# Mamba-2 layer with a mixture of experts: the tokens of 13 of 39 expert slots are transposed by small transfers and 32x32 squares on VectorE

## The chip, the cores and the metric

One Trainium2 chip, 8 cores, one launch. Each core computes one of the 8 batch rows (2048 tokens of width 1024) and shares nothing with the others. The metric is the device time of the slowest core in microseconds (us), the median of several runs.

## The reference, cut to what matters

```
x = L0_attn_x                                   # (8, 2048, 1024) f32
xn = layernorm(x)
attn: zxbcdt = xn @ in_proj_w                   # 1024 -> 4384: z 2048, xBC 2304, dt 32
      xBC = silu(causal 4-tap conv(xBC)); scan over time with 32 heads, state 64x128
      g = (y + D * x_part) * silu(z), RMS norm over 2048, @ out_proj_w   # 2048 -> 1024
ffn:  w, sel = top_k(xn @ gate_w.T, 2); softmax(w)
      out = sum over the 2 chosen experts of w * (xn @ expert_w[e].T)    # 8 experts, 1024 -> 1024
x = x + attn(xn) + ffn(xn)
```

## The kernel before

Each core works in four stages. Up to about 35 us the 16 chunks of 128 tokens are normalised and the normalised tokens are stored in HBM as `xnd` (bf16). Up to about 275 us TensorE projects (`x_proj`, `z_proj`) and VectorE applies the convolution. From about 276 to 437 us come the experts, the stage of this change. The rest is the chunked scan and the output projection.

For the experts, the tokens are sorted by expert and padded to **39 slots** of 128 tokens, each slot with one expert. A slot `s` passes through these steps:

- GpSimd (`slot_in`, L750) gathers 128 rows of `xnd` into the tile `XST[s % 3]` (128 tokens on the partitions x 1024 features). It waits until slot `s - 3` has left that tile.
- TensorE (`slot_transpose`, L1100) turns the tile with 8 transposes of 128x128 into PSUM (`PT`), and ScalarE (`slot_t_out`, L1376) copies it to `XTT[s % 2]`: features on the partitions, tokens along the row.
- TensorE (`slot_expert`, L1110) does 16 matmuls of 128x128 by 512 columns into one half of `PA` (`s % 2`). It waits for the copy (`st_ev`) and until VectorE has read that half for slot `s - 2` (`e_ev`).
- VectorE (`slot_out`, L1715) multiplies by the router's weight into `YST[s % 2]`, and SyncE (`slot_out`, L608) stores it in `ysd`.

Every engine's order is written out by hand, as one loop over `s`. In iteration `s` TensorE first transposes slot `s + 1` and then multiplies slot `s`. Other work shares these loops. Before its store in iteration `s`, SyncE loads 512 KB of the output projection's weights (`out_weights`, iterations up to 19), which ScalarE casts two iterations later (`out_weight`, up to iteration 21); SyncE waits for the cast of two loads before (`wo_cast`). In iterations 22 and 23 SyncE also issues two loads each of `XF` (`pair_x`), in 31 and 32 again. TensorE turns blocks of B after slots 17 and 20 and of x after slots 26, 27, 29 and 30. VectorE has a copy of B's (`b_out`) in iterations 16 and 19.

Expert weights lie in `WE[k]`, one tile for each of the 8 blocks of 128 features; feature `128 k + p` is on partition `p`.

Of the kernel before, what the change touches and what calls it, by code (L numbers as in the profile page):

```python
# [17 lines left out]
D = 1024  # L18
# [23 lines left out]
LATE_ROW_AT = [2, 5, 8, 11]  # L42
WOUT_AT = [s for s in range(20) if s not in LATE_ROW_AT]

# [50 lines left out]
def transpose_uses():  # L95
    r = Ring()
    for c in range(NCH):
        r.add(("xn", c))
    for n in range(NXU):
        if n == N_RANK:  # L100
            r.add(("rank", 0))
        if n == N_SEG:
            r.add(("seg", 0))
            r.add(("seg", 1))
        if n == IDS_AT[0]:
            r.add(("ids", 0))
# [22 lines left out]
    return r  # L129

# [23 lines left out]
def build_nc():  # L154
# [23 lines left out]
    with ExitStack() as top:  # L178
# [10 lines left out]
        wz_ld = [sem("wz_ld%d" % i) for i in range(2)]  # L189
        wq_ld = [sem("wq_ld%d" % i) for i in range(4)]  # L190
        we_ld = sem("we_ld")
# [36 lines left out]
        zero = sem("zero")  # L228
        mhalf = sem("mhalf")
# [8 lines left out]
        xs_ld = [sem("xs_ld%d" % i) for i in range(3)]  # L238
        e_mm = sem("e_mm")
# [27 lines left out]
        fin = sem("fin")  # L267
# [155 lines left out]

        def rooms(name, n, cols, dt, first=()):
# [52 lines left out]
        def read_out(key):  # L477
# [20 lines left out]
            return st_ev, i + 1  # L498
# [9 lines left out]
        def wt_of(ft):  # L508

            return ft % NWT, ft // NWT + 1  # L510

# [38 lines left out]
        def prog_sync(e):  # L550
# [62 lines left out]

            def pair_x(p, j):
# [43 lines left out]
            def last_out():  # L658
                c = NCH - 1
                b = c % NXC  # L660
                for j in range(2):
                    sl = slice(j * 512, j * 512 + 512)
                    e.wait_ge(fin, j + 1)
# [3 lines left out]
            for s in range(NSLOT):  # L667
                if s in WOUT_AT:
# [37 lines left out]
        def prog_gpsimd(e):  # L706
# [43 lines left out]
            def slot_in(s):  # L750
# [8 lines left out]
                if s >= 3:  # L759
                    e.wait_ge(st_tr, s - 2)  # L760
# [6 lines left out]
            e.memset(HALO[:], 0.0).then_inc(zero, 1)  # L767
            e.memset(MHALF[:], -0.5).then_inc(mhalf, 1)
            e.wait_ge(mhalf, 1)
# [137 lines left out]
        def prog_tensor(e):  # L907
# [192 lines left out]
            def slot_transpose(s):  # L1100
# [9 lines left out]
            def slot_expert(s):  # L1110
# [8 lines left out]
                e.wait_ge(st_ev, s + 1)  # L1119
# [154 lines left out]
        def prog_scalar(e):  # L1274
# [53 lines left out]
            e.wait_ge(zero, 1)  # L1328
# [47 lines left out]
            def slot_t_out(s):  # L1376
                e.wait_ge(st_tr, s + 1)
# [4 lines left out]
                e.copy(XTT[s % 2][:], tpb(("slot", s), True)  # L1382
                       ).then_inc(st_ev, 1)

# [38 lines left out]
            for s in range(NSLOT):  # L1423
                if s + 1 < NSLOT:
# [43 lines left out]
        def prog_vector(e):  # L1468
# [254 lines left out]

            def decay_x(c):
                e.wait_ge(sx_ev, 2 * c + 2)
                if c == 1:
                    e.wait_ge(st_tr, NSLOT)
# [55 lines left out]
            def residual(c, j):  # L1783
                b = c % NXC
                sl = slice(j * 512, j * 512 + 512)
                if j == 0:
                    e.wait_ge(rms, c + 1)
                    e.wait_ge(xc_ld[b], 16 * (c // NXC + 1))
                    if c >= NCH - NEAR:
                        e.wait_ge(u_add[b], 16 * (c // NXC + 1))  # L1790
                e.wait_ge(o_mm, 2 * c + j + 1)
                li = e.scalar_tensor_tensor(XC[b][:, sl], PZ[:, sl],  # L1792
                                            RMS[:, c:c + 1], XC[b][:, sl],
                                            ALU.mult, ALU.add)
                if c < NCH - 1:
                    li.then_inc(o_ev, 1)
                else:
                    li.then_inc(fin, 1)

            for s in range(NSLOT):  # L1800
# [4 lines left out]
                slot_out(s)  # L1805
                if s == 29:
# [91 lines left out]
def make_inputs(L0_attn_x, L0_attn_in_proj_w, L0_attn_conv_w, L0_attn_conv_b,  # L1898
# [9 lines left out]
    def tiles(w, n, f):  # L1908
# [20 lines left out]
        we=np.ascontiguousarray(we.reshape(NE, NK, 128, D).transpose(0, 2, 1, 3)  # L1929
                                .reshape(NE, 128, NK * D)),  # L1930
# [10 lines left out]
```

## Time and profile before

| | |
|---|---|
| median of 3 runs | 622.82 us (622.45 to 623.66) |
| the profiled execution, device time | 622.24 us |
| its span on the slowest core (core 3) | 620.7 us |
| spans of the 8 cores | 617.7 to 620.7 us |
| TensorE matmul busy | 594.1 us (96%) |
| VectorE busy | 411.5 us (66%) |
| ScalarE busy | 387.4 us (62%) |
| GpSimd busy | 187.6 us (30%) |
| issued by SyncE (q1) | 80.0 MB, 38.9% of the 16 DMA engines' time |
| issued by GpSimd (q0) | 54.9 MB, 47.8% |

How to read it: the span runs from the first to the last instruction of the slowest core. Matmuls are pipelined and their ends are modelled, so the time between the starts of two groups tells more than a duration. DMA-issuing instructions of SyncE, and those of ScalarE, aren't counted as busy; they show in the timeline with `q` behind the engine's name. PE is TensorE, PEld its weight loads, DVE VectorE, ACT ScalarE, POOL GpSimd, SP SyncE.

### The profile page before, as it was taken

To read this page: it belongs to the slowest core of one execution; us is meant where nothing else is said; L and a number is where in the kernel's file an instruction comes from. 1 tells how busy PE (TensorE), PEld (TensorE's weight loads), DVE (VectorE), ACT (ScalarE), POOL (GpSimd) and SP (SyncE) were. 2 spreads that over 40 slices of the span, in tenths; PEclk is the share of its full clock that TensorE was granted. 3 is DMA by queue.
4 is the path that set the end of the run, shared out by engine and by line. 5 is a ranking of instruction groups with operands and counts; after the bars stand their busy time and mean duration, and the time that the engine had idled before them with its cause. 6 is when DMAs were issued, how large, how long until landed. Compare 5 with 4: busy or idle time off the path is not lost.

```text
span 620.7 us, 12417 instructions; the slowest of 8 cores (617.7 to 620.7 us)
## 1 busy us (share of the span) xinstructions
PE 594.1 (96%) x3686; PEld 304.6 (49%) x3686; DVE 411.5 (66%) x473; ACT 387.4 (62%) x504; POOL 187.6 (30%) x279
## 2 busy tenths in 40 slices
PE   1799999999999999999999999999899999999997
PEld 1765444444444444445555555555345545545543
DVE  3683587886999997723343332446787887888873
ACT  2465676848666687753444433335598888888853
POOL 4366323121131032023222122210363444343422
PEclk9999999999999999999999999999989999999999
DMA  8989999999999999858878865381699999998846
GB/s 190 291 274 147 185 196 202 212 200 198 204 195 198 188 193 196 205 153 247 229 239 267 254 188 160 118 238 70 188 297 323 307 330 286 268 273 241 271 120 204
DMA packets 72382, 135.68 MB, mean 219 GB/s; under 512 B 7232, under 2 KB 30016, under 8 KB 72320
## 3 DMA queue, kind: packets, MB, share of 16 engines
q0 software_dynamic: 23888, 54.88, 47.8%
q1 hardware_dynamic: 48432, 80.00, 38.9%
q8 instruction: 35, 0.57, 0.4%
q14 instruction: 27, 0.22, 0.1%
HBM read 112.66 MB, written 39.58 MB: 245 GB/s over the span
## 4 chain that ended last, share of the span: by engine, by line
PE 73%; DMA 7%; DVE 7%; ACT 4%; issue 4%; POOL 2%; DVEq 2%; ACTq 0%; POOLq 0%; SPq 0%
PE PA L1130 22%; PE PZ L1201 17%; PE PA L944 10%; PE PZ L967 8%; DVE ACC L1485 4%; DMA sxd<-SXF 4%; DMA WZ<-wz 3%; PE PT L1105 3%; PE PT L1186 2%; PE PT L1173 2%; PE PT L1096 2%; PE PT L1175 2%; PE PA L1155 2%; DVEq L1484 1%; ACT ACC L1299 1%
## 5 line engine op out<-in xcount | busy, mean ns | idle before, releaser
L1485 DVE SCALAR_TENSOR_TENSOR ACC<-XB,CF,ACC 128x1024 f32<-128x1024 bf16 x108 | 137.7, 1283 | 37.2 <-ACT ACC L1299 31.1
L1130 PE MATMUL PA<-WE,XTT 128*128 x624 | 141.3, 379 | 0.2 <-issue 0.2
L944 PE MATMUL PA<-XN,WT 128*128 128x512 bf16 x576 | 130.2, 379 | 0.8 <-ACT ACC L1299 0.8
L1201 PE MATMUL PZ<-WOUT,GTT 128*128 128x512 bf16 x512 | 121.3, 381 | 1.2 <-DVE XC L1792 1.2
L1719 DVE TENSOR_SCALAR YST<-PA,WSL 128x1024 bf16<-128x1024 f32 x39 | 50.1, 1284 | 106.3 <-PE PA L1130 106.3
L967 PE MATMUL PZ<-WZ,XN 128*128 128x512 bf16 x480 | 111.7, 379 | 0.7 <-ACT ZST L1317 0.6
L1382 ACT COPY XTT<-PT 128x1024 bf16<-128x1024 bf16 x39 | 39.5, 1012 | 88.6 <-PE PT L1105 88.6
L1130 PEld LDWEIGHTS PA<-WE,XTT 128*128 128x128 bf16 x624 | 59.6, 98 | 65.0 <-issue 0.6
L944 PEld LDWEIGHTS PA<-XN,WT 128*128 128x128 bf16 x576 | 56.1, 98 | 68.1 <-issue 2.1
L761 POOL DMA_INDIRECT XST<-xnd,IDX x39 | 37.2, 954 | 133.4 <-PE PT L1105 96.2
L1201 PEld LDWEIGHTS PZ<-WOUT,GTT 128*128 128x128 bf16 x512 | 49.0, 98 | 56.6 <-issue 3.2
L967 PEld LDWEIGHTS PZ<-WZ,XN 128*128 128x128 bf16 x480 | 45.8, 98 | 54.9 <-issue 1.8
L728 POOL DMA_DIRECT2D WE<-we x64 | 34.5, 547 | 75.6 <-PE PA L944 33.0
L1309 ACT ACTIVATE SXF<-ACC 128x1024 bf16<-128x1024 f32 x32 | 34.0, 1062 | 37.0 <-DVE ACC L1485 27.1
L1397 ACT CAST YG<-PT 128x512 bf16<-128x512 f32 x64 | 35.6, 589 | 14.7 <-PE PT L1175 14.7
L1299 ACT ACTIVATE ACC<-PA,CF 128x1024 f32<-128x1024 f32 x36 | 43.9, 1219 | 0.0
L1752 DVE TENSOR_TENSOR YG<-YG,EC 128x1024 bf16<-128x1024 bf16 x32 | 22.0, 688 | 23.6 <-ACT YG L1397 23.6
L1404 ACT COPY GTT<-PT 128x1024 bf16<-128x1024 bf16 x32 | 30.7, 1007 | 10.8 <-PE PT L1186 10.8
L1389 ACT COPY SX<-PT 128x1024 bf16<-128x1024 bf16 x32 | 31.1, 1015 | 9.0 <-PE PT L1096 7.4
L1745 DVE TENSOR_TENSOR PA<-PA,WST 128x1024 f32<-128x1024 f32 x30 | 35.5, 1224 | 1.6 <-PE PA L1155 1.5
L1296 ACT CAST XB<-PA 128x1024 bf16<-128x1024 f32 x36 | 36.6, 1015 | 0.0
L869 POOL TENSOR_SCALAR RMS<-SS 128x1 f32<-128x1 f32 x16 | 4.4, 277 | 99.8 <-ACT SQJ L1415 99.8
(160 smaller groups left out, 716.8 us busy)
## 6 DMA issues: line engine op xcount, KB each, us to landing
WE<-we POOLq DMA_DIRECT2D x64, 256.0 KB
ysd<-YST SPq DMA_DIRECT2D x39, 256.0 KB
XR<-x SPq DMA_DIRECT2D x16, 512.0 KB, 21.1
sxd<-SXF SPq DMA_DIRECT2D x32, 256.0 KB, 13.8
WOS<-wo SPq DMA_DIRECT2D x16, 512.0 KB
XF<-sxd SPq DMA_DIRECT2D x32, 256.0 KB
SZ<-szd SPq DMA_DIRECT2D x16, 512.0 KB
XC<-x SPq DMA_DIRECT2D x16, 512.0 KB, 9.6
```

Of the source, the lines that this page charges most:

```text
L761: e.indirect_dma_start(out=XST[s % 3][:], out_offset=None, in_=xnd, in_offset=bass.IndirectOffsetOnAxis(ap=IDX[:, s:s + 1], axis=0)).then_ ...
L944: li = e.matmul(PA[:, (n % 2) * 1024 + j * 512: (n % 2) * 1024 + (j + 1) * 512], WT[b][:, k * 128:(k + 1) * 128], XN[:, k * L + half * D + ...
L967: li = e.matmul(z_bank(u), XN[:, k * L + c * 128:k * L + (c + 1) * 128], rhs, start=(k == 0), stop=(k == NK - 1))
L1130: li = e.matmul(PA[:, (s % 2) * 1024 + j * 512: (s % 2) * 1024 + (j + 1) * 512], XTT[s % 2][:, k * 128:(k + 1) * 128], WE[k][:, bass.ds(fi ...
L1201: li = e.matmul(PZ[:, j * 512:(j + 1) * 512], GTT[c % 2][:, k * 128:(k + 1) * 128], WOUT[:, k * D + j * 512: k * D + (j + 1) * 512], start ...
L1296: e.copy(XB[b][:, 4:1028], ps).then_inc(xb_ev, 1)
L1299: e.activation(ACC[b][:], ps, AF.Identity, scale=CF[:, C_CW + ft * 4:C_CW + ft * 4 + 1], bias=CF[:, C_CB + ft:C_CB + ft + 1]).then_inc(acc ...
L1382: e.copy(XTT[s % 2][:], tpb(("slot", s), True)).then_inc(st_ev, 1)
L1397: e.copy(YG[c % 2][:, q * 512:(q + 1) * 512], tpb(("y", 4 * c + i))).then_inc(yb_ev, 1)
L1485: li = e.scalar_tensor_tensor(ACC[b][:], XB[b][:, 4 - t:1028 - t], CF[:, C_CW + ft * 4 + t:C_CW + ft * 4 + t + 1], ACC[b][:], ALU.mult, AL ...
L1719: e.tensor_scalar(YST[s % 2][:], PA[:, (s % 2) * 1024:(s % 2 + 1) * 1024], WSL[:, s:s + 1], None, ALU.mult).then_inc(e_ev, 1)
L1745: e.tensor_tensor(sl, sl, mid(WST[:, c * NH:(c + 1) * NH], 32, NH), ALU.mult).then_inc(s_dec, 1)
```

## The change

`TURN` lists slots 18 to 30. For these 13 slots TensorE's 8 transposes and ScalarE's copy are left out. In their place:

- 16 transfers move the gathered tile into a tile of squares, `XSQ`: each takes 32 tokens (partitions) x 256 features and puts them on other 32 partitions. SyncE issues 8 of them and ScalarE 8 (two functions `squares`, in iteration `s` for slot `s + 2`). They wait for the gather and, from the third turned slot on, until the tile of squares is free (`turned`).
- VectorE (`turn`) waits for all 16 (`sq_ld`) and turns the tile with one instruction in 32x32 squares from `XSQ` to `XTT`. It stands behind `slot_out(s)`, for slot `s + 2`. It reads with a step of 8 elements and writes without a gap.
- TensorE's matmuls of a turned slot wait for `turned`; GpSimd's gather of slot `s + 3` waits for `sq_ld` of slot `s`, not for the transposes.

For all 39 slots the features are dealt to partitions otherwise: feature `8 p + k` is on partition `p` in block `k`. The host lays out `we` so, with the same shape of the loads, and the remaining 26 slots' transposes read `XST` with a step of 8 elements. A few semaphores are merged (`zero` and `mhalf`, `fin` and `o_ev`, `wz_ld[0]` and `wq_ld[0]`).

```diff
+TURN = list(range(18, 31))
...
     for s in range(NSLOT):
-        r.add(("slot", s))
+        if s not in TURN:
+            r.add(("slot", s))
...
+        XSQ = [at("XSQ%d" % i, D, BF16, off) for i, off in enumerate(
+            [early[4], early[5], XNO + 14 * 2048, XNO + 15 * 2048])]
...
+        def in_squares(s):
+
+
+            i = TURN.index(s)
+            return XSQ[i % 2 + (2 if s < 18 else 0)], sq_ld[i % 2], 256 * (i // 2 + 1)
...
+            def squares(s):
+                i = TURN.index(s)
+                sq, landed, n = in_squares(s)
+                e.wait_ge(xs_ld[s % 3], 16 * (s // 3 + 1))
+                if i >= 2:
+                    e.wait_ge(turned, i - 1)
+                for a in (0, 1):
+                    for g in range(4):
+                        e.dma_start(out=sq[32 * a:32 * a + 32,
+                                           256 * g:256 * g + 256],
+                                    in_=XST[s % 3][32 * g:32 * g + 32,
+                                                   256 * a:256 * a + 256]
+                                    ).then_inc(landed, 16)
...
             for s in range(NSLOT):
+                if s + 2 in TURN:
+                    squares(s + 2)
                 if s in WOUT_AT:
                     out_weights(WOUT_AT.index(s))
...
-                if s >= 3:
-                    e.wait_ge(st_tr, s - 2)
+                if s - 3 in TURN:
+                    sq, landed, n = in_squares(s - 3)
+                    e.wait_ge(landed, n)
+                elif s >= 3:
+                    e.wait_ge(st_tr, tensor_turned(s - 3))
...
                     li = e.transpose(dst[:, k * 128:(k + 1) * 128],
-                                     XST[s % 3][:, k * 128:(k + 1) * 128],
+                                     XST[s % 3][:, bass.ds(k, 128, NK)],
                                      ident)
...
-                e.wait_ge(st_ev, s + 1)
+                if s in TURN:
+                    e.wait_ge(turned, TURN.index(s) + 1)
+                else:
+                    e.wait_ge(st_ev, tensor_turned(s))
...
             for s in range(NSLOT):
                 if s + 1 < NSLOT:
-                    slot_transpose(s + 1)
+                    if s + 1 not in TURN:
+                        slot_transpose(s + 1)
...
+                if s in (18, 19):
+                    e.wait_ge(e_mm, NCH)
+                for a in (2, 3):
...
             for s in range(NSLOT):
-                if s + 1 < NSLOT:
+                if s + 2 in TURN:
+                    squares(s + 2)
+                if s + 1 < NSLOT and s + 1 not in TURN:
                     slot_t_out(s + 1)
...
+            def turn(s):
+                sq, landed, n = in_squares(s)
+                e.wait_ge(landed, n)
+                e.wait_ge(e_mm, s - 1)
+                e.transpose(
+                    XTT[s % 2][:].rearrange("p (k g i) -> p k g i", k=NK, g=4),
+                    sq[:].rearrange("p (g j k) -> p k g j", g=4, k=NK)
+                ).then_inc(turned, 1)
...
                 slot_out(s)
+                if s + 2 in TURN:
+                    turn(s + 2)
...
-        we=np.ascontiguousarray(we.reshape(NE, NK, 128, D).transpose(0, 2, 1, 3)
-                                .reshape(NE, 128, NK * D)),
+        we=np.ascontiguousarray(we.reshape(NE, 128, NK * D)),
```

How this moves instructions is shown at three places. **SyncE's queue**, iterations 17 to 19 before (each: the load of output weights, then the store of the slot):

```order
L605 DMA WOS_177<-wo 128x1024 [waits wo_cast]
L611 DMA ysd<-YST_173 128x1024 [waits e_ev]
L605 DMA WOS_176<-wo 128x1024 [waits wo_cast]
L611 DMA ysd<-YST_172 128x1024 [waits e_ev]
L605 DMA WOS_177<-wo 128x1024 [waits wo_cast]
L611 DMA ysd<-YST_173 128x1024 [waits e_ev]
```

and iterations 18 and 19 of the changed kernel (L640 the squares, L623 the loads of output weights, L629 the store):

```order
L640 DMA XSQ_178<-XST_158 32x256 [waits xs_ld2,turned]
L640 DMA XSQ_178<-XST_158 32x256 x7
L623 DMA WOS_176<-wo 128x1024 [waits wo_cast]
L629 DMA ysd<-YST_172 128x1024 [waits e_ev]
L640 DMA XSQ_179<-XST_156 32x256 [waits xs_ld0,turned]
L640 DMA XSQ_179<-XST_156 32x256 x7
L623 DMA WOS_177<-wo 128x1024 [waits wo_cast]
L629 DMA ysd<-YST_173 128x1024 [waits e_ev]
```

In each iteration 8 issues of 32 x 256 elements now stand ahead of the load and the store, the first with the waits.

**ScalarE's queue**, iterations 18 to 20 before (L1382 the copy of the transposed tokens, L1372 the cast of output weights):

```order
L1382 COPY XTT_169<-PT 128x1024 [waits st_tr,e_mm]
L1372 ACTIVATE WOUT<-WOS_176,CF 128x1024 [waits wo_ld0]
L1382 COPY XTT_168<-PT 128x1024 [waits st_tr,e_mm]
L1372 ACTIVATE WOUT<-WOS_177,CF 128x1024 [waits wo_ld1]
L1382 COPY XTT_169<-PT 128x1024 [waits st_tr,e_mm]
```

and iterations 18 and 19 of the changed kernel (L1436 the squares, L1413 the cast):

```order
L1436 DMA XSQ_178<-XST_158 32x256 [waits xs_ld2,turned]
L1436 DMA XSQ_178<-XST_158 32x256 x7
L1413 ACTIVATE WOUT<-WOS_176,CF 128x1024 [waits wo_ld0]
L1436 DMA XSQ_179<-XST_156 32x256 [waits xs_ld0,turned]
L1436 DMA XSQ_179<-XST_156 32x256 x7
L1413 ACTIVATE WOUT<-WOS_177,CF 128x1024 [waits wo_ld1]
```

The copies are gone, and 8 issues stand ahead of each cast.

**VectorE's queue**, iterations 17 to 20 before (L1719 the weighting of a slot's result, L1712 the copy of B's block):

```order
L1719 TENSOR_SCALAR YST_173<-PA,WSL 128x1024 [waits e_mm,ys_st1]
L1719 TENSOR_SCALAR YST_172<-PA,WSL 128x1024 [waits e_mm,ys_st0]
L1712 COPY BTM<-PT 128x1024 [waits bt_tr]
L1719 TENSOR_SCALAR YST_173<-PA,WSL 128x1024 [waits e_mm,ys_st1]
L1719 TENSOR_SCALAR YST_172<-PA,WSL 128x1024 [waits e_mm,ys_st0]
```

and iterations 18 to 20 of the changed kernel (L1778 the weighting, L1771 the copy of B's block, L1787 the turn):

```order
L1778 TENSOR_SCALAR YST_172<-PA,WSL 128x1024 [waits e_mm,ys_st0]
L1787 STREAM_TRANSPOSE XTT_168<-XSQ_178 128x1024 [waits sq_ld0,e_mm]
L1771 COPY BTM<-PT 128x1024 [waits bt_tr]
L1778 TENSOR_SCALAR YST_173<-PA,WSL 128x1024 [waits e_mm,ys_st1]
L1787 STREAM_TRANSPOSE XTT_169<-XSQ_179 128x1024 [waits sq_ld1,e_mm]
L1778 TENSOR_SCALAR YST_172<-PA,WSL 128x1024 [waits e_mm,ys_st0]
L1787 STREAM_TRANSPOSE XTT_168<-XSQ_178 128x1024 [waits sq_ld0,e_mm]
```

Behind each weighting stands the turn of the slot after next.

## Rows read from the trace of the kernel before

**Rows 1.** Spans and clocks of the cores; the stretches are core 3: busy time (instructions), clock, DMA.

```profile
core 3: 620.7 us, clock 0.997
...
340.00:404.00 64.00, 63.82 (x419) 33.87 (x417) 22.45 (x19) 26.13 (x26) 15.06 (x16) 1.00 0.59 185
...
344.00:352.00 8.00, 8.00 (x56) 4.23 (x54) 2.77 (x3) 4.12 (x4) 1.88 (x2) 1.00 0.78 246
...
382.00:402.00 20.00, 20.00 (x135) 10.76 (x134) 7.02 (x6) 6.96 (x8) 4.14 (x5) 1.00 0.41 133
```

**Rows 2.** The chain of waits at one slot; then the token transposes from 340 to 402 us.

```profile
347.64 0.45 PE PT L1105 x8
348.09 3.45 PE PA L1130 x16
...
L1105 PE MATMUL PT<-CB,XST x120: 219/219/219, 343.6 to 401.3; 128*128 128x128 bf16 x120
```

**Rows 3.** Groups by line: line, engine, operation, count | busy us, mean ns | idle and releasers.

```profile
L1719 DVE TENSOR_SCALAR YST<-PA,WSL 128x1024 bf16<-128x1024 f32 x39 | 50.1, 1284 | 106.3 <-PE PA L1130 106.3
...
L1628 DVE TENSOR_TENSOR HOTP<-OFFS,CB 128x1024 bf16<-128x1024 f32 x4 | 4.9, 1226 | 0.3
...
L1712 DVE COPY BTM<-PT 128x1024 bf16<-128x1024 bf16 x2 | 1.4, 682 | 0.0
```

**Rows 4.** The timeline across one slot: start us, us, engine, line, operation [idle before].

```profile
347.27 0.65 PEld L1105 LDWEIGHTS PT<-CB,XST 128*128 128x128 bf16 x8
...
347.82 1.28 DVE L1719 TENSOR_SCALAR YST<-PA,WSL 128x1024 bf16<-128x1024 f32 x1 [2.62 <-PE PA L1130]
347.87 3.18 PEld L1130 LDWEIGHTS PA<-WE,XTT 128*128 128x128 bf16 x16
347.93 3.62 PE L1130 MATMUL PA<-WE,XTT 128*128 x16
348.24 1.01 ACT L1382 COPY XTT<-PT 128x1024 bf16<-128x1024 bf16 x1 [1.84 <-PE PT L1105]
349.04 0.94 POOL L761 DMA_INDIRECT XST<-xnd,IDX  x1 [3.16 <-PE PT L1105]
349.15 1.15 ACT L1372 ACTIVATE WOUT<-WOS,CF 128x1024 bf16<-128x1024 f32 x1
349.18 0.32 SPq L611 DMA_DIRECT2D ysd<-YST  x1
350.37 0.33 SPq L605 DMA_DIRECT2D WOS<-wo  x1
```

**Rows 5.** The timeline of SyncE's queue: DMA issues.

```profile
472.33 0.51 SPq L641 DMA_DIRECT2D SZ<-szd  x1
472.88 0.43 SPq L627 DMA_DIRECT2D XF<-sxd  x1
...
402.61 0.32 SPq L611 DMA_DIRECT2D ysd<-YST  x1
403.02 1.00 SPq L627 DMA_DIRECT2D XF<-sxd  x2
```

**Rows 6.** The last store and one busy store: timeline, waits, DMA queues.

```profile
618.23 0.33 SPq L664 DMA_DIRECT2D out<-XC  x1
...
SPq L703 <- DMA out<-XC: 1.5, 1, 1.5
...
DMA  8899981000000000000000005899972000000000
...
436.90 0.32 SPq L611 DMA_DIRECT2D ysd<-YST  x1
...
439.96 1.41 POOL L842 DMA_INDIRECT U<-ysd,PU  x1 [8.18 <-DMA ysd<-YST]
```

**Rows 7.** DMA packets and queues from 366 to 371 us.

```profile
DMA packets 1348, 1.26 MB, mean 253 GB/s; under 512 B 70, under 2 KB 1047, under 8 KB 1347
...
q1 hardware_dynamic: 1266, 0.98, 59.0%
```

More of the change, by code:

```diff
@@ L42 @@
 LATE_ROW_AT = [2, 5, 8, 11]
+TURN = list(range(18, 31))
+N_TURN_EARLY = sum(s < 18 for s in TURN)
 WOUT_AT = [s for s in range(20) if s not in LATE_ROW_AT]
@@ L129, in transpose_uses, with tensor_turned @@
     return r
+def tensor_turned(s):
+    return sum(v not in TURN for v in range(s + 1))
 def halves(c):
@@ L188, in build_nc @@
         wt_ld = [sem("wt_ld%d" % i) for i in range(NWT)]
-        wz_ld = [sem("wz_ld%d" % i) for i in range(2)]
         wq_ld = [sem("wq_ld%d" % i) for i in range(4)]
+        wz_ld = [wq_ld[0], sem("wz_ld1")]
         we_ld = sem("we_ld")
@@ L227, in build_nc @@
         route = sem("route")
-        zero = sem("zero")
-        mhalf = sem("mhalf")
+        fills = sem("fills")
         xnd_st = sem("xnd_st")
@@ L238, in build_nc @@
         xs_ld = [sem("xs_ld%d" % i) for i in range(3)]
+        sq_ld = [sem("sq_ld%d" % i) for i in range(2)]
+        turned = sem("turned")
         e_mm = sem("e_mm")
@@ L497, in read_out @@
                 return yt_ev, i + 1
-            return st_ev, i + 1
+            return st_ev, tensor_turned(i)
         tp_order = list(tp.of)
@@ L765, in slot_in @@
                 ).then_inc(xs_ld[s % 3], 16)
-            e.memset(HALO[:], 0.0).then_inc(zero, 1)
-            e.memset(MHALF[:], -0.5).then_inc(mhalf, 1)
-            e.wait_ge(mhalf, 1)
+            e.memset(HALO[:], 0.0).then_inc(fills, 1)
+            e.memset(MHALF[:], -0.5).then_inc(fills, 1)
+            e.wait_ge(fills, 2)
             def store_z(u):
@@ L1376, in slot_t_out @@
             def slot_t_out(s):
-                e.wait_ge(st_tr, s + 1)
+                e.wait_ge(st_tr, tensor_turned(s))
                 if s < 2:
@@ L1383, in slot_t_out, with squares @@
                        ).then_inc(st_ev, 1)
+            def squares(s):
+                i = TURN.index(s)
+                sq, landed, n = in_squares(s)
+                e.wait_ge(xs_ld[s % 3], 16 * (s // 3 + 1))
+                if i >= 2:
+                    e.wait_ge(turned, i - 1)
+                if s in (18, 19):
+                    e.wait_ge(e_mm, NCH)
+                for a in (2, 3):
+                    for g in range(4):
+                        e.dma_start(out=sq[32 * a:32 * a + 32,
+                                           256 * g:256 * g + 256],
+                                    in_=XST[s % 3][32 * g:32 * g + 32,
+                                                   256 * a:256 * a + 256]
+                                    ).then_inc(landed, 16)
             def sx_out(c, h):
@@ L1722, in slot_out @@
                                 ).then_inc(e_ev, 1)
+            def turn(s):
+                sq, landed, n = in_squares(s)
+                e.wait_ge(landed, n)
[4 more added lines that the diff above has]
+                ).then_inc(turned, 1)
             def decay_x(c):
@@ L1726, in decay_x @@
                 if c == 1:
[L1727 removed]
+                    e.wait_ge(st_tr, tensor_turned(NSLOT - 1))
                 if c >= 2:
@@ L1791, in residual @@
                 e.wait_ge(o_mm, 2 * c + j + 1)
[L1792 to L1798, printed above, removed]
+                e.scalar_tensor_tensor(XC[b][:, sl], PZ[:, sl],
+                                       RMS[:, c:c + 1], XC[b][:, sl],
+                                       ALU.mult, ALU.add).then_inc(o_ev, 1)
             for s in range(NSLOT):
```

5 lines of the change are left out of this document (2 added, 3 removed).

## The prediction

> **What bounds the kernel now.** I first read the spans of the cores and the stretches [rows 1]: core 3 sets the time, its span lies within 3 us of the others', the granted clock was 1.00 in the expert stage (2.4 GHz), and from 340 to 404 us TensorE was busy for 63.8 of 64.0 us, while VectorE had 22.5 and ScalarE 26.1. So the stage is TensorE's. The chain of waits [rows 2] says the same: it stays on TensorE and alternates between 0.45 us of token transposes and 3.45 us of matmuls, 3.90 us for a slot without extra work. The transposes of 15 slots (x120) lie between 343.6 and 401.3 us; those of slots 18 to 30 are 13 of them. The timeline of a slot [rows 4] shows that the other engines are early: VectorE sat idle for 2.62 us before the weighting, ScalarE 1.84 us before the copy, and SyncE issues two DMAs in a slot.
>
> **What goes.** 13 x 0.45 = 5.85 us of transposes, all on the chain [rows 2]. ScalarE's copy of 1.01 us [rows 4] frees time that nobody waits for. If the new path kept up, the profiled execution's device time of 622.24 us would become 616.4. The median of the runs shown is 622.82, 0.58 higher, so 617.0 against that. What counts is whether a turned slot is ready every 3.45 us.
>
> **What comes, priced singly.**
> - *One issue of a square, d.* No row shows one of 32 rows. Issues with one piece per partition take 0.32 to 0.33 us [rows 4, 5], with four pieces 0.43, and 0.04 to 0.09 us pass between two [rows 5]. Down that slope (128 pieces 0.32, 512 pieces 0.43) 32 pieces are 0.29, with a gap of 0.05 to 0.06 about 0.35. Bounds: 0.15 (an estimate: half of the shortest row, as a quarter of the partitions might cost less than the slope says) and 0.50 (two issues in 1.00 us, [rows 5]). I take **0.35**, so 2.80 for eight. ScalarE's queue has no row; I take the same.
> - *From the last issue to the landing, l.* The last store of 256 KB was issued at 618.23, and SyncE waited for it 1.5 us after the issue's 0.33 [rows 6]. In the strip of that answer (616 to 621 us, slices of 0.125 us) it moves data for seven slices, 0.9 us; a sixteenth of the bytes leaves 0.66 us, the lower bound. The busy store of 436.90 had landed when GpSimd began at 439.96: 2.7 us, the upper bound. I take **1.0**: nearer to the quiet one, as from 382 to 402 us the DMA engines are busy 0.41 of the time, but in 344 to 352 us 0.78 [rows 1].
> - *The turn.* Not in the trace. A VectorE operation over 1024 columns takes 1.23 us at one element a cycle and 0.68 at two [rows 3]. I take **1.23**, with 0.68 and 2.33 (a second pass at the rows' slope) as ends.
> - *The step of 8 elements in the other 26 slots' transposes.* Eight weight loads of 98 ns take 0.65 us under matmuls [rows 4]. I take nothing; it can't gain, and at worst all 208 loads come onto the path, 208 x 0.098 = 20 us.
>
> The Trainium skill, Advanced Engine Details and Errata, section SBUF Cachelines, says that SBUF is read in lines of 16 bytes, that at least two accesses to a line are needed for full speed, and that a new line at each access costs extra. A step of 8 bf16 is 16 bytes, so by this rule both readers are slowed; that would be rival 4.
>
> **The loop that sets the pace.** In SyncE's order the squares of slot v + 3 stand behind the store of slot v. So: end of slot v's matmuls to the weighting 0.34, the weighting 1.28, to the store's issue 0.08 [rows 4], the issue with its gap 0.41 [rows 5], eight squares 2.80, landing 1.00, wake-up 0.08, turn 1.23, wake-up 0.08 to the start of slot v + 3. Sum **7.30 us**. Slots v + 1 and v + 2 run meanwhile, so this is 3.65 us for a slot: 0.20 above 3.45, 0.25 below today's 3.90. SyncE's own work, 2.80 + 0.41 = 3.21, would fit. I charge 0.20 to the 7 slots without other hindrance: **1.4 us**.
>
> **What else stands in those queues.** ScalarE casts output weights (1.15, [rows 4]) in iterations 17 to 21, each behind eight squares: 2.80 + 1.15 = 3.95 a slot, 0.50 too much, 2.5 us over five. One cast (1.15) is covered, since slots 18 and 19 find both tiles of squares free. That leaves **1.35 us**, and nothing if the queue issues while the engine casts. SyncE's load of output weights waits for that cast (in [rows 4] it goes out 1.19 us after the store) and so passes the lateness on to its store. In iterations 22 and 23 SyncE issues two loads of XF, 1.00 us [rows 5]; on a loop of two slots I charge half, **1.0 us** for both (0 to 2).
>
> **What is hidden.** GpSimd's gather now waits for a landing some 1.4 us before slot s starts, in place of transposes 3.45 us before. The tile is wanted when SyncE comes to the squares of slot s + 3, 3.45 + 2.1 us after that start. The gather needs 0.94 [rows 4] and, at the upper bound, 2.7: over 3 us to spare. If it weren't there, SyncE's whole block would shift by the lack. VectorE does 1.28 + 1.23 = 2.51 in 3.45. The PSUM ring loses 13 users, and the merged semaphores are waited for where TensorE, VectorE and SyncE waited for the same events before; I charge nothing.
>
> **Sum.** -5.85 + 1.4 + 1.35 + 1.0 = -2.1 us: 620.1 against the profiled execution, **620.7** against the median. About 0.2% (1.25 us) is what a measurement can tell here from no change, so this is faster.
>
> **Rivals.**
> 1. *The transfers keep up.* With 2.40 for eight squares or a shorter landing the loop falls under 6.90 and all 5.85 us come: **617.0**. For it: SyncE's cost per piece is small. Against: a quarter of the rows did not visibly make any issue cheap.
> 2. *The loop merely replaces the transposes.* With the store's whole 1.5 us as landing it is 7.80, 3.90 a slot: **622.8**. The Trainium skill, DMA: Bandwidth & Descriptors, section Anatomy of one DMA, gives a fixed cost of about 2.0 us a transfer (on GpSimd's path), whatever its size; from 0.35 of issue that leaves 1.65, a loop of 7.95 and, as an estimate, 623.9. The last store's 1.83 us in all, data included, speaks against so much.
> 3. *Slower: squares late in full rings.* In 366 to 371 us q1 took 59.0% of 16 x 5 us for 1266 packets, mostly 512-byte ones, 37 ns each [rows 7]. 512 pieces of 512 bytes for each slot are 1.2 us on every DMA engine, beside 0.78 x 3.90 = 3.0 us that slots 18 to 21 already use [rows 1]: 4.2 in 3.45. XF follows in 22 and 23. If landing takes 1.8 us in 8 slots (2.7 less the 0.9 of its own bytes) and d is 0.40, the loop is 8.50, 4.25 a slot, +2.8; the other five at 3.85 give -0.25: **625.4**. It decides once 8 d + l passes 4.30 (3.80 in my sum). The place is SyncE's queue; slots 18 to 25 would show it.
> 4. *Slower: the step of 16 bytes.* A turn of 2.33 us makes the loop 8.40, 4.20 a slot, 13 x 0.30 = +3.9: **626.7**; weight loads slowed with it come on top. For it: no row reads with such a step. Against: weight loads have slack under the matmuls, VectorE 0.9 us a slot.
>
> That the change doesn't do what it says can be left out: the order shows 13 transposes gone and 13 turns in.
>
> **Chances.** My forecast 0.35, with a range of its own from 618.8 to 621.9 (0.32 faster, 0.03 within 0.2%); rival 1 0.17; rival 2 0.17 (0.14 within 0.2%, 0.03 slower); rival 3 0.21; rival 4 0.10. Faster 0.49, within 0.2% 0.17, slower 0.34. The range runs from 616.6, just under rival 1, to 627.4, past rivals 3 and 4 at their prices; the worse halves of both, about 0.12, stay outside.
>
> **What would show it.** In the profile after: no idle time of TensorE before unturned slots; starts of turned slots 3.6 to 4.0 us apart, closer in 26 to 30 than in 19 to 24; TensorE's waits there released by the turn, and the turn's by transfers, not by the weighting; ScalarE's cast behind eight issues. d, l and the turn can be read directly: 0.35, 1.0, 1.23. I am wrong if TensorE is idle elsewhere, if the turned slots are limited by VectorE or by the gather, or if transposes of the other slots take over 0.45 us.

## The result, and the profile after

The changed kernel takes **656.63 us** (median of 4 runs, 656.13 to 660.23), the kernel before beside it 623.24 (4 runs, 622.45 to 624.79): a ratio of **1.0556, 95% interval 1.0529 to 1.0584**. It is 33.4 us slower; forecast were 2.1 us faster, in a range that ended 4.6 us above the median.

The profiled execution's span is 654.4 us on core 5, the other cores lie between 650.7 and 653.6, so this is no matter of one core. Stretches of core 5 (columns as in [rows 1]):

```profile
279.00:345.00 66.00, 66.00 (x417) 35.71 (x416) 23.52 (x21) 25.77 (x25) 17.42 (x20) 1.00 0.82 248
345.00:430.00 85.00, 60.10 (x260) 25.92 (x258) 43.24 (x28) 12.77 (x12) 13.23 (x14) 0.88 0.55 159
430.00:465.00 35.00, 35.00 (x218) 18.69 (x218) 15.61 (x15) 12.91 (x16) 4.80 (x4) 0.95 0.47 146
```

The loss is where the turned slots are. From 345 to 430 us TensorE is idle for 24.9 us, and its granted clock in this stretch is lower: 0.88, where [rows 1] had 1.00. The weighting of slot 16 starts at 345.75 and that of slot 31 at 439.18, 93.4 us apart; before they were 61.2 apart (343.92 and 405.15). That is 32.2 of the 33.4 us. The intervals up to slot 30 are 4.8 to 8.0 us, where 3.6 to 4.0 were forecast; the last, up to the unturned slot 31, is 3.95. The 13 that end with a turned slot add up to 81.5 us, before to 53.4. That is 28.1 of the 32.2; the other 4.1 are the interval before them, slot 17's.

Lines of the page's groups, with the issues as their own lines of the trace show them (min/median/max in ns):

```profile
L1170 PE MATMUL PA<-WE,XTT 128*128 x624 | 152.2, 399 | 21.0 <-DVE XTT L1787 17.9
L1787 DVE STREAM_TRANSPOSE XTT<-XSQ 128x1024 bf16<-128x1024 bf16 x13 | 26.0, 1996 | 37.7 <-DMA XSQ<-XST 37.7
```

```profile
L640 SPq DMA_DIRECT2D XSQ<-XST x104: 507/576/1515, 343.1 to 423.5; - x104
L1436 ACTq DMA_DIRECT2D XSQ<-XST x104: 514/598/1757, 341.3 to 421.4; - x104
```

TensorE waits for the turn, and all 13 turns wait for squares, as the forecast's chain has it. But one issue takes 0.51 to 0.60 us (least and median). The same 624 matmuls took 141.3 us before (379 ns each), now 152.2: 10.9 us go to the lower clock. SyncE's queue in the timeline (start us, us):

```profile
356.45 4.97 SPq L640 DMA_DIRECT2D XSQ<-XST  x8
361.51 0.51 SPq L623 DMA_DIRECT2D WOS<-wo  x1
362.12 0.38 SPq L629 DMA_DIRECT2D ysd<-YST  x1
362.65 5.14 SPq L640 DMA_DIRECT2D XSQ<-XST  x8
367.89 0.52 SPq L623 DMA_DIRECT2D WOS<-wo  x1
368.50 0.39 SPq L629 DMA_DIRECT2D ysd<-YST  x1
369.08 6.17 SPq L640 DMA_DIRECT2D XSQ<-XST  x8
```

There is hardly a gap in this stretch of the queue: each block of eight starts when the store before it is out, 6.20 and 6.43 us after the last block. SyncE does one slot's issues in 4.97 + 0.51 + 0.38 us and the gaps, and TensorE needs 3.45. The chain of waits shows the same (its shares by line, then start us, us, what):

```profile
by line: SPq L640 36.6%; PE PA L1170 22.3%; DMA XSQ<-XST 9.0%; issue 8.1%; DVE XTT L1787 6.0%; ACTq L1436 5.7%; SPq L629 3.4%; DVE YST L1778 2.6%; SPq L659 2.0%; SPq L623 1.4%; ACT WOUT L1413 1.1%; PE PT L1142 1.0%; PE PT L1215 0.2%; SPq L6
...
406.35 2.53 DMA XSQ<-XST
409.04 2.00 DVE XTT L1787
411.04 0.69 issue
411.73 5.44 PE PA L1170 x16
417.34 1.30 DVE YST L1778
```

Between 340 and 440 us the largest part is the issuing of squares. After it come the landing, the turn, and a group of matmuls that takes 5.44 us after 1.85 us of idling, in place of 3.45 [rows 2].

Two more losses are at unturned work. ScalarE's queue, and TensorE at the same place:

```profile
341.27 5.44 ACTq L1436 DMA_DIRECT2D XSQ<-XST  x8
346.86 1.01 ACT L1423 COPY XTT<-PT 128x1024 bf16<-128x1024 bf16 x1 [6.92 <-issue]
```

```profile
348.57 8.42 PE L1170 MATMUL PA<-WE,XTT 128*128 x32 [2.99 <-ACT XTT L1423]
...
399.08 0.99 PE L1133 MATMUL PT<-CB,XF 128*128 128x128 bf16 x8 [3.95 <-DMA XF<-sxd]
```

The copy of slot 17, which is not turned, stood behind the eight issues for slot 18, and TensorE waited 2.99 us for it. At 399.08 it had waited 3.95 us for XF.

### The profile page after: what moved, and what is told of

Same layout as the page of the kernel before. It is cut to its first block, busy times and chain, and to the rows that moved or that the text cites. A ratio compares the mean times of both kernels' runs of the same rounds, so it can differ in the third digit from the quotient of the medians.

```text
span 654.4 us, 12441 instructions; the slowest of 8 cores (650.7 to 654.4 us)
## 1 busy us (share of the span) xinstructions
PE 601.7 (92%) x3582; PEld 303.8 (46%) x3582; DVE 436.3 (67%) x486; ACT 374.8 (57%) x491; POOL 189.4 (29%) x279
## 4 chain that ended last, share of the span: by engine, by line
PE 62%; DVE 8%; DMA 7%; SPq 7%; issue 5%; ACT 4%; DVEq 3%; POOL 2%; ACTq 1%; POOLq 0%
PE PZ L1241 16%; PE PA L1170 15%; PE PA L981 10%; PE PZ L1004 8%; SPq L640 6%; DMA sxd<-SXF 4%; DVE ACC L1544 4%; DMA WZ<-wz 2%; PE PT L1213 2%; PE PT L1226 2%; PE PT L1215 2%; PE PT L1133 2%; PE PT L1142 2%; PE PA L1195 1%; DMA XSQ<-XST 1%
## 5 line engine op out<-in xcount | busy, mean ns | idle before, releaser
L1170 PE MATMUL PA<-WE,XTT 128*128 x624 | 152.2, 399 | 21.0 <-DVE XTT L1787 17.9
L1170 PEld LDWEIGHTS PA<-WE,XTT 128*128 128x128 bf16 x624 | 62.5, 102 | 97.8 <-issue 40.1
L1778 DVE TENSOR_SCALAR YST<-PA,WSL 128x1024 bf16<-128x1024 f32 x39 | 49.7, 1274 | 77.0 <-PE PA L1170 77.0
L1423 ACT COPY XTT<-PT 128x1024 bf16<-128x1024 bf16 x26 | 26.3, 1012 | 70.1 <-PE PT L1142 63.1
L1787 DVE STREAM_TRANSPOSE XTT<-XSQ 128x1024 bf16<-128x1024 bf16 x13 | 26.0, 1996 | 37.7 <-DMA XSQ<-XST 37.7
L1461 ACT COPY GTT<-PT 128x1024 bf16<-128x1024 bf16 x32 | 30.7, 1008 | 10.9 <-PE PT L1226 10.8
```

What stands on the lines that cost most here:

```text
L1170: li = e.matmul(PA[:, (s % 2) * 1024 + j * 512: (s % 2) * 1024 + (j + 1) * 512], XTT[s % 2][:, k * 128:(k + 1) * 128], WE[k][:, bass.ds(fi ...
L1778: e.tensor_scalar(YST[s % 2][:], PA[:, (s % 2) * 1024:(s % 2 + 1) * 1024], WSL[:, s:s + 1], None, ALU.mult).then_inc(e_ev, 1)
```

## The experiments

The first runs are about two theories. *Rate*: the eight issues of a slot fill SyncE's queue. *Loop*: the sequence of store, issues, landing, turn, matmuls and weighting, two slots long, is too long. With measured prices both give nearly the same: the queue 8 x 0.62 + 0.61 = 5.6 us a slot (6.2 with a load of output weights), the loop 0.34 + 1.28 + 0.08 + 0.61 + 8 x 0.62 + 2.1 + 0.08 + 2.00 + 0.08 = 11.5, 5.8 a slot. Experiments without an interval are single runs. The sum of intervals named is always from the weighting of slot 16 to that of slot 31 (61.2 before, 93.4 changed). One more kernel, x1_sync_half, was to leave ScalarE's half of the squares out; it gave no result, and y4_sync_all asks its question.

### Is it the turn, or the step?

**x2_dense_turn**: the turn reads its squares without a step; the features come out in another order, so part of the rearrangement is left out.

```diff
-                    sq[:].rearrange("p (g j k) -> p k g j", g=4, k=NK)
+                    sq[:].rearrange("p (k g j) -> p k g j", g=4, k=NK)
```

> The turn reads its squares without a step, so that the features land in another order; nothing else is changed. The turn took 2.00 us. Theory step (a step of 16 bytes slows the read): it falls to 1.15 to 1.30. Theory turn (turning costs 2 us in any case): it stays at 1.9 to 2.1. For the time: if the loop through SyncE's queue sets the pace (two slots are about 0.34 + 1.28 + 0.5 + 5.0 + landing + turn), 0.75 us less in the loop gives 0.3 to 0.4 a slot, 4 to 6 us in all; if only the queue's own work sets it, under 2 us.

660.29 us against 625.9 before. The turn became 0.75 us shorter (2.00 to 1.25), and the time did not:

```profile
L1787 DVE STREAM_TRANSPOSE XTT<-XSQ x13: 1245/1245/1246, 354.1 to 433.4; 128x1024 bf16<-128x1024 bf16 x13
```

So the step of 16 bytes costs VectorE 0.75 us, and nobody waits for just that.

**x4_no_turn**: no slot is turned; what is left is the new layout, in which the transposes of all 39 slots read with a step of 8 elements.

```diff
-TURN = list(range(18, 31))
+TURN = []
```

> Turns no slot: all 39 are transposed by TensorE, with the step of 8 elements in what it reads, so the change is there without its turned slots. Theory step (the weight loads of 146 ns, up from 98, come partly onto the path, 0.49 to 0.50 us a slot in place of 0.45): 39 x 0.045 = 1.8 us slower than before, 1.0028 to 1.0032. Rival (the difference between the two traces is noise): 1.000 within its interval. Nothing of the 33 us stays in either case, with the granted clock back at 0.99 to 1.00.

627.67 us (10 runs), ratio 1.0029 [1.0008, 1.0049]. Its line for the slots' weight loads:

```profile
L1142 PEld LDWEIGHTS PT<-CB,XST 128*128 128x128 bf16 x312 | 25.7, 147 | 7.4
```

A load took 147 ns in place of 98, and slots were 3.94 to 3.95 us apart in place of 3.90. 39 x 0.045 = 1.8 us is the price of the layout; for the 26 slots of the change it is 1.2.

### What makes an issue long?

**x3_every_other**: every second slot is turned, which halves the work of the queues.

```diff
-TURN = list(range(18, 31))
+TURN = list(range(18, 31, 2))
```

> Turns only the 7 slots 18, 20, ..., 30. The transfers' issue work per pair of slots, 5.0 us and two stores, fits into the 7.4 us that a pair then takes. Theory rate (the queues' work sets the pace): all of it hides, 7 x 0.45 is won less about 1.5 for the slower strided transposes, 621 to 623 us. Theory loop (squares of slot v + 2 start 2.2 us after slot v starts, behind the store of slot v - 1; then 5.0 of issues, 1 to 2 of landing, 2.1 of turn): 10.3 to 11.3 us from one turned slot's start to the next's, in place of 7.8, so 638 to 648 us.

651.08 us, sum of intervals 86.0: worse than either theory. In SyncE's queue there are gaps now:

```profile
358.55 0.32 SPq L629 DMA_DIRECT2D ysd<-YST  x1
358.96 4.84 SPq L640 DMA_DIRECT2D XSQ<-XST  x8
363.90 0.51 SPq L623 DMA_DIRECT2D WOS<-wo  x1
364.51 0.38 SPq L629 DMA_DIRECT2D ysd<-YST  x1
364.98 0.47 SPq L623 DMA_DIRECT2D WOS<-wo  x1
368.97 0.32 SPq L629 DMA_DIRECT2D ysd<-YST  x1
```

From one store ahead of squares, at 358.55, to the next, at 368.97, pass 10.4 us for two slots: eight issues, a landing, the turn, and the weighting behind the turn on VectorE. Rate does not bind here, and the loop does. (TensorE also waited 3.47 us for the copy of slot 17 and 5.25 us for XF; neither theory had these in it.) ScalarE's eight issues began only at 363.02, so SyncE's eight had its queue as good as alone and still took 4.84 us: the length is no quarrel between the two queues.

**y4_sync_all**: SyncE issues all 16, ScalarE none.

```diff
-                for a in (0, 1):
+                for a in range(4):
...
-                if s + 2 in TURN:
-                    squares(s + 2)
                 if s + 1 < NSLOT and s + 1 not in TURN:
```

> SyncE issues all 16 squares of a turned slot, ScalarE none; the result is that of the changed kernel. Theory contention (two queues at once slow each other's issues from 0.32 to 0.58): with one queue an issue is 0.32 to 0.35, 16 are 6.2 us with gaps, as much as the changed kernel's 8 with a store and a load, and the time stays near 655. Theory fixed cost (0.5 to 0.6 whatever the other queue does): 16 are 9.8 us, a turned slot takes 10.5 to 11, 13 x 4.4 us more: 705 to 720 us.

722.72 us against 621.68: with an idle partner an issue is as long as ever (median 591 ns), and the loss is 101 us in place of 33, a little over the 705 to 720 us expected.

```profile
356.46 10.03 SPq L640 DMA_DIRECT2D XSQ<-XST  x16
366.59 0.53 SPq L623 DMA_DIRECT2D WOS<-wo  x1
367.22 0.38 SPq L629 DMA_DIRECT2D ysd<-YST  x1
```

**y2_hbm_source**: the same pieces, read from fixed rows of `xnd` in HBM, not from the gathered tile; the output leaves out the gather of those slots. **y3_wide**: 16 issues of 128 partitions x 64 elements from the tile in SBUF; it leaves out the rearrangement.

```diff
-                                    in_=XST[s % 3][32 * g:32 * g + 32,
-                                                   256 * a:256 * a + 256]
+                                    in_=xnd[32 * g:32 * g + 32,
+                                            256 * a:256 * a + 256]
```

```diff
-                    for g in range(4):
...
+                for j in range(8):
+                    e.dma_start(out=sq[:, 64 * j:64 * j + 64],
+                                in_=XST[s % 3][:, 64 * j:64 * j + 64]
```

> The 16 transfers of a turned slot read their 32 x 256 pieces from fixed rows of the tokens in HBM, not from the gathered tile (other tokens' data); number, shape, queues and waits stay. Theory SBUF source (both ends in SBUF cost 0.25 us more to issue): issues fall to about 0.32, and the time to 620 to 632 us. Theory shape (32 partitions, or a destination that starts at a partition other than 0, costs it): they stay at 0.50 to 0.60 and the time at 650 to 660.

> The same 16 issues a turned slot, SBUF to SBUF, but each 128 partitions x 64 features within the same partitions (no exchange, so the data are not transposed rightly; 2048 pieces of 128 bytes a slot, not 512 of 512 bytes). Theory shape (32 partitions cost more to issue than 128): issues fall to about 0.32. Theory SBUF source: they stay at 0.50 to 0.60. Four times the pieces load the DMA engines more, so the time may stay over 645 us either way; what is read is the duration of an issue.

649.23 and 658.7 us against 621.68. The first lies just outside the times of both theories (620 to 632 and 650 to 660). SyncE's issues, first y2_hbm_source:

```profile
L640 SPq DMA_DIRECT2D XSQ<-xnd x104: 308/419/2038, 339.9 to 416.1; - x104
```

then y3_wide:

```profile
L639 SPq DMA_DIRECT2D XSQ<-XST x104: 465/602/1902, 342.5 to 427.3; - x104
```

The number of partitions (32 or 128) does not matter, the source does: from HBM an issue takes 0.31 to 0.42 us, from SBUF to SBUF 0.5 to 0.6 (least and median). Every issue in the trace of before had HBM on one side. It is not the source alone: a block of eight from HBM takes some 3.6 us, 0.46 from start to start, still more than the 0.35 forecast. And with issues at this price the kernel is still 27.6 us slower, with a sum of intervals of 89.3. Its SyncE queue has gaps:

```profile
359.57 0.34 SPq L629 DMA_DIRECT2D ysd<-YST  x1
360.06 3.63 SPq L640 DMA_DIRECT2D XSQ<-xnd  x8
363.79 0.37 SPq L623 DMA_DIRECT2D WOS<-wo  x1
366.81 0.34 SPq L629 DMA_DIRECT2D ysd<-YST  x1
```

From 364.16 to 366.81 SyncE has nothing to issue. So the loop binds here: from SyncE's last issue to the turn pass 3.0 us in the median, where the changed kernel has 2.1. A cheaper issue out of HBM, with its longer landing, takes away little.

**w2_all_tiny**: 16 issues a slot, but from the third turned slot on each moves 32 x 32 elements; that data is left out.

```diff
+                w = 256 if i < 2 else 32
...
-                                           256 * g:256 * g + 256],
+                                           256 * g:256 * g + w],
```

> The changed kernel with its sixteen issues a slot, but from the third turned slot on each moves 32 x 32 elements (2 KB) in place of 32 x 256. It leaves out that data. Theory issue (SyncE's and ScalarE's eight issues of 0.62 us set the pace, whatever they move): 1.040 to 1.056, turned slots still over 5.5 us apart. Theory bytes (full rings make the issues and the landings long): under 1.025, issues under 0.45 us.

657.88 us (4 runs), ratio 1.0540 [1.0515, 1.0566], issues 507/575 ns: an eighth of the bytes changes nothing beyond the intervals. The cost is by the issue, not by the byte.

### Rate or loop?

**z3_all_deep**: the change with a third tile of squares; the squares of slot s + 3, not s + 2, are issued in iteration s.

```diff
-            return XSQ[i % 2 + (2 if s < 18 else 0)], sq_ld[i % 2], 256 * (i // 2 + 1)
+            return XSQ[i % 3], sq_ld[i % 3], 256 * (i // 3 + 1) + 16 * (i % 3 == 2)
...
-                if s + 2 in TURN:
-                    squares(s + 2)
+                for v in TURN:
+                    if max(16, v - 3) == s:
+                        squares(v)
```

> The whole change with its sixteen transfers a slot, and the same third tile and lead of three slots. Theory queue (SyncE's eight issues of 0.62 us plus the store and the loads of output weights and XF fill its queue): it can't deliver a slot in less than 5.6 us, 6.2 to 6.7 with the loads, so 13 slots cost 22 to 32 us over the 3.9 of before: 1.030 to 1.050. Theory loop (latency behind the store is the bound): 1.000 to 1.010.

657.82 us (4 runs), ratio 1.0548 [1.0520, 1.0576]: a slot more of lead gives nothing, as SyncE's queue stays full. The ratio lies a little above what I had expected of a full queue (1.030 to 1.050). From its first square to the end of its last SyncE needs 81.5 us for the 13 slots (343.95 to 425.48), in the changed kernel 81.0 (343.13 to 424.16). TensorE's waits have moved: 8.99 us for the copy of slot 17, which now stands behind 16 issues on ScalarE, 8.81 for XF, and only 3.7 for turns. From VectorE's timeline, a wait that the change did not have:

```profile
374.27 1.28 DVE L1780 TENSOR_SCALAR YST<-PA,WSL 128x1024 bf16<-128x1024 f32 x1 [1.00 <-DMA ysd<-YST]
```

The weighting waits for the store of two slots before, which is queued behind squares. So **rate binds when all slots are turned, and the loop binds when every second one is** or when an issue is cheaper (y2_hbm_source); taking away one leaves the other.

### And with few issues?

**y1_four_issues**: two issues on either queue, each 32 x 1024 elements on the same partitions; the same bytes, without the rearrangement.

```diff
-                    for g in range(4):
...
+                    e.dma_start(out=sq[32 * a:32 * a + 32, :],
+                                in_=XST[s % 3][32 * a:32 * a + 32, :]
+                                ).then_inc(landed, 16)
```

> Each turned slot's 16 transfers become 4 (2 on each queue), each 32 partitions x 1024 features within the same partitions: the same bytes, but no exchange between the partitions, so the turned slots' data are not transposed rightly. All waits stay, and the turn stays at 2.00 us. Theory issue work (the two queues' issuing sets the pace): an issue still takes 0.5 to 0.6 us, a queue has 1.2 us a slot, the loop through SyncE's queue is 0.34 + 1.28 + 0.1 + 0.5 + 1.2 + 1.2 + 0.1 + 2.0 + 0.1 = 6.8 us for two slots, just under 6.9, and nearly all of the 5.85 us is won: 0.992 to 0.997 of before, with the slower strided transposes of 26 slots (1.2 us) taken off. Theory bytes or turn (the moved bytes or VectorE's 3.3 us a slot set the pace): the turned slots stay 5 us and more apart, over 640 us.

631.67 us (4 runs), ratio 1.0163 [1.0142, 1.0184], sum of intervals 71.8. Most of the loss goes, but no gain comes: my expectation missed. The next four kernels look for the rest. **z1_four_deep** is this one with the lead of z3_all_deep, **z4_four_deep_dense** has the dense turn besides, **z2_four_late** turns slots 24 to 30 alone:

```diff
-TURN = list(range(18, 31))
+TURN = list(range(24, 31))
```

> Four transfers a slot, and a third tile of squares: the transfers of slot s + 3, not s + 2, are issued in iteration s. It leaves out the rearrangement of the squares. In y1_four_issues TensorE still waited, though SyncE's queue had room. Theory A (the loop of store, issues, landing and turn for two slots, with landings of 2 to 4 us, is what is left): one slot more of lead hides it, no turn waits for a transfer except the first, and the time is 0.992 to 0.997 of before (-5.85 + 1.8 of the weight loads' step = -4 us). Theory B (transfers and output weights crowd each other in the DMA rings in slots 18 to 24, and the lead doesn't help as the output weights come late instead): 1.008 to 1.018, as in y1_four_issues.

> z1_four_deep with a turn that reads its squares without a step (1.25 us in place of 2.00; the features come out in another order, so it leaves out part of the rearrangement). If VectorE's time mattered in the chain, it is over 0.3% faster than z1_four_deep; if the turn is covered by the lead, the two agree within 0.2%.

> y1_four_issues (four transfers a slot, no rearrangement), but only slots 24 to 30 turned, where SyncE loads no output weights and no XF. Theory A (the loop): the loop of about 0.34 + 1.28 + 0.08 + 0.41 + 1.24 + 2.1 + 0.08 + 2.00 + 0.08 = 7.6 us for two slots is 3.8 a slot, no gain: 1.000 to 1.004. Theory B (crowded rings): with them quiet the landings are short, 7 x 0.45 = 3.1 us are won less 1.8 of the weight loads' step: 0.996 to 0.999.

Ratios 1.0151 [1.0125, 1.0177], 1.0127 [1.0108, 1.0146] and 1.0093 [1.0062, 1.0124]. The first is theory B's number, the last is above both, and the dense turn makes no difference beyond the intervals. The trace of z1_four_deep shows that the loss now comes in lumps, at the start and at XF:

```profile
347.09 9.65 PE L1168 MATMUL PA<-WE,XTT 128*128 x32 [4.15 <-ACT XTT L1421]
...
384.69 0.61 PE L1131 MATMUL PT<-CB,XF 128*128 128x128 bf16 x8 [3.32 <-DMA XF<-sxd]
385.56 5.54 PE L1168 MATMUL PA<-WE,XTT 128*128 x16 [0.27 <-issue]
```

Each lump is a wait and then matmuls at a lower clock: the granted clock was 0.50 from 347 to 352 us and 0.67 from 385.5 to 390.6.

**w1_four_tiny** moves 32 x 64 elements from the third turned slot on; **w3_tiny_ordered** also puts ScalarE's squares behind its copy and has the dense turn; **w5_xf_early** also issues XF one iteration earlier. All leave out the data not moved.

```diff
                 if s + 1 < NSLOT and s + 1 not in TURN:
                     slot_t_out(s + 1)
+                if s + 2 in TURN:
+                    squares(s + 2)
```

```diff
-                if 22 <= s < 24:
-                    pair_x(0, 2 * s - 44)
-                    pair_x(0, 2 * s - 43)
+                if 21 <= s < 23:
+                    pair_x(0, 2 * s - 42)
+                    pair_x(0, 2 * s - 41)
```

> y1_four_issues, but from the third turned slot on each of the four transfers moves 32 x 64 elements (4 KB) in place of 32 x 1024: 11 of the 13 tiles of squares are hardly filled. It leaves out that data and the rearrangement. Theory bytes (the rest of the loss with few issues comes from 256 KB more a slot in the DMA rings, ahead of squares, output weights and XF): 0.995 to 1.003. Theory fixed (each landing takes its 2 us and more however small): 1.012 to 1.018, as in y1_four_issues.

> w1_four_tiny, with two more hindrances taken out: ScalarE's transfers stand behind its copy of slot s + 1 and not ahead of it, and the turn reads without a step. Left are four small issues a slot and the step of the weight loads. If these were all there is to the loss, 13 x 0.45 less 1.8 us come out: 0.992 to 0.996, and turned slots 3.45 us apart. If it stays above 1.000, the loop of store, issue, landing and turn itself is too long, also with quiet rings.

> w3_tiny_ordered, with the four loads of XF issued one iteration earlier, in 21 and 22. It leaves out the same data. In w3_tiny_ordered turned slots were 3.45 to 3.9 us apart, but two lumps remained: +5.9 us at slots 18 and 19 (the first squares landed 6.95 us after their issue) and +3.6 us at slot 25, where TensorE waited 2.00 us for XF and then ran a group of matmuls in 5.45 us. Theory lumps (XF is just in time before, and late once the slots ahead of it run at 3.45): the second lump goes, 3 us less, 1.000 to 1.003. Theory other (TensorE waits there for something else): 1.005 to 1.008, with the wait put down to another releaser.

Ratios 1.0091 [1.0065, 1.0117], 1.0064 [1.0037, 1.0090] and 1.0046 [1.0030, 1.0062]. The bytes are worth 0.7% of y1_four_issues' 1.6%, but even this much lighter path wins nothing. The three kernels lie between or above the numbers of both theories, so neither alone is the rest. In w3_tiny_ordered six turned slots have the interval shorter by 0.44 to 0.45 us than before, as hoped (3.45 to 3.46, and 3.90 where B or x is turned as well); but the first squares, issued at 341.21, land after 6.95 us, and XF is late by 2.00. Its chain there:

```profile
341.21 0.61 SPq L640
...
341.87 6.95 DMA XSQ<-XST
...
351.01 6.33 PE PA L1168 x16
```

In w5_xf_early no core's TensorE waits for XF any more, so the wait came from where XF's loads stood. That the time gains by it is not shown: the intervals of the two ratios overlap, and 1.0046 lies 0.16% above what I had expected. Two of its spans, of eight from 618.2 to 626.7 us:

```profile
core 3: 626.7 us, clock 0.992
...
core 6: 618.2 us, clock 0.997
```

Seven cores end between 618.2 and 621.5, like those of the kernel before (617.7 to 620.7), one at 626.7. On that one TensorE waited 3.25 us for a turn at 381.65 and then took 6.43 us for 16 matmuls. The squares of that turn, 4 KB each, were issued 1.2 us after the last load of XF and landed 7.07 us after SyncE's first of them. The metric is the slowest core, and a path with such a landing on it has eight chances of a late one.

**w4_copy_first**: the change itself, with ScalarE's order as in w3_tiny_ordered and nothing else.

> The changed kernel, with ScalarE's eight squares of slot s + 2 behind its copy of slot s + 1. It differs only at slots 17 and (no copy) 18 on: in the changed kernel TensorE waits 2.99 us for the copy of slot 17, an unturned one, behind the squares of slot 18. Theory queue order: that wait goes, 3 us less, 1.049 to 1.053. Theory rate: the next slot waits for its squares instead and nothing is won: 1.054 to 1.058.

657.23 us (4 runs), ratio 1.0529 [1.0505, 1.0553]. The interval takes in both expectations; the trace speaks for the second. TensorE no longer waits for slot 17's copy, and waits for slot 18 instead:

```profile
352.77 6.52 PE L1170 MATMUL PA<-WE,XTT 128*128 x16 [4.28 <-DVE XTT L1787]
```

## Why the prediction was wrong, point by point

- **What bounds the kernel, and the gross gain: right.** TensorE's chain was the bound, and where squares were in time (w3_tiny_ordered) a turned slot took 0.45 us less.
- **One issue of a square, d: the step that failed.** Taken as 0.35, with bounds 0.15 and 0.50; measured 0.51 to 0.60, and 0.62 from start to start, which is what the 0.35 stood for. The slope from 512 pieces down to 32 was drawn through rows that all have HBM on one side ([rows 4], [rows 5]); y2_hbm_source and y3_wide show that the source counts (0.46 from start to start out of HBM, 0.62 out of SBUF) and 32 or 128 partitions do not; the 0.11 between 0.35 and 0.46 stays unexplained. From it follows the second error: "SyncE's own work, 2.80 + 0.41 = 3.21, would fit". It is 8 x 0.62 + 0.61 = 5.6, and 6.2 to 6.4 with the output weights. This is the size of the 6.27 us that a turned slot took on average, in place of 4.11, and 28.1 of the 32.2 us. But d is not alone: with d at 0.35 the measured l and turn would still make the loop 7.30 + 1.10 + 0.77 = 9.2, 4.6 a slot (an estimate from these numbers), over the 3.90 of before.
- **l**: 1.0 taken. From SyncE's last issue to the turn's start I read 1.5 to 3.1 us in the changed kernel, in quiet slots of y1_four_issues 2.1; the first squares of y1_four_issues landed after 7.07. Most of the changed kernel's were within the bounds (up to 2.7). Rival 2 had l at 1.5 to 1.65, nearer than the forecast. The Trainium skill, DMA: Bandwidth & Descriptors, section Anatomy of one DMA, has a fixed cost of about 2.0 us on GpSimd's path; on the two queues here it was 0.58 + 2.1 = 2.7 with the issue.
- **The turn**: 1.23 taken, 2.00 measured, within its ends. Without the step it takes 1.25, so the estimate from one element a cycle was good and the step was the miss. The Trainium skill, Advanced Engine Details and Errata, section SBUF Cachelines, has a penalty when each access goes to another line of 16 bytes; both traces agree: VectorE 2.00 in place of 1.25 us, TensorE's weight loads 147 in place of 98 ns.
- **The other slots' transposes**: nothing taken, 0.045 us a slot measured, 1.2 us in all. Eight of them took 0.49 on the chain, which I had named as a sign of being wrong.
- **The loop**: 7.30 taken, 11.5 with measured prices. Its steps were the right ones, and it was mis-sized by d, l and the turn. With all 13 slots turned, though, it was the queue that bound, which the forecast had cleared.
- **ScalarE**: the cast did stand behind eight issues (it sat idle ahead of its casts for 24.1 us in the changed kernel, with its own issues in the queue). The step missed another instruction of the same queue, the copy of slot 17: TensorE waited 2.99 us for it. w4_copy_first takes this wait away and 4.28 us for the squares of slot 18 stand in its place.
- **XF**: the price of its issues was about right; when it is wanted was not looked at. Before, TensorE began on it 5.05 us after the last issue (370.65 to 375.70) without a wait. In the changed kernel it was there 0.33 us after the last issue (at 394.80) and waited 3.95: the issues were late, behind the squares, more than the landing. It waited 1.56 to 8.81 us in all the other kernels with squares but w5_xf_early, and 0.49 already in x4_no_turn.
- **The clock: its fall is not in the prediction at all.** 10.9 us of the loss are the expert matmuls at 399 in place of 379 ns. Every idle stretch was priced as its own length.
- **Rivals.** Rival 3 named the place (SyncE's queue), the sign, and the point, 8 d + l above 4.30; measured is 5.0 + 2.1 = 7.1. Its price of 625.4 was taken just past that point, at 8 x 0.40 + 1.8 = 5.0, and its reason, full rings, was not the one: w2_all_tiny lost as much with an eighth of the bytes. Rival 4's mechanism is there too and by itself worth 1.2 us, since the turn's length alone changed nothing.

The sum again with measured terms: -5.85 for the transposes, +24.9 of TensorE idle from 345 to 430 us, +10.9 for the clock, +1.2 for the step: +31.2 of 33.4. The rest was not separated (idling before 345 us and transposes at the lower clock are in it).

What stays open: why some squares land only after 7 us (6.95 in w3_tiny_ordered, 7.07 in y1_four_issues and w5_xf_early). Loads of output weights, of XF and gathers were under way at these places, but no run took those away. Nor is it shown why an issue out of SBUF takes longer.

## What to carry to other kernels

Before transposes of 0.45 us are replaced by transfers, add up every issue that a queue makes in one period, at the price of an issue with the same two memories, and compare it with the period: here 5.6 to 6.4 against the 3.45 that TensorE needs. Do it for the queue and for the loop, as mending one leaves the other. When the engine that bounds the kernel can begin to idle, price its slower clock afterwards, and the loads that are just in time now.

## What the runs showed of the hardware

- An issue from SBUF to SBUF took 0.5 to 0.6 us (least and median) on SyncE and ScalarE, with 32 or 128 partitions, 2 to 64 KB, the other queue busy or idle. From HBM to SBUF in the same form it took 0.31 to 0.44. Stores to HBM took 0.32 us before, and 0.38 to 0.52 right behind squares in the changed kernel.
- VectorE turns 128x1024 bf16 elements in 32x32 squares in 1.245 us, and in 2.00 when it reads with a step of 16 bytes. Transposes on TensorE that read so load their weights in 147 ns, not 98, mostly under other work: 0.045 us for eight show.
- Behind many idle stretches, of 1.85 to 8.96 us, 16 matmuls took 4.9 to 6.5 us in place of 3.45. In the changed kernel the granted clock was 0.50 (1.2 GHz) from 373.1 to 378.0 us, behind 3.56 us of idling. Behind others it stayed at 1.00 (2.4 GHz), as from 359.9 to 363.6 behind 2.52 us. From 345 to 430 us, with TensorE busy for 60.1 of 85 us, the mean of the two levels was 0.88.
